# Attention in a convolution block: all eight key tiles of every second chunk transposed by DMA

### What is the reference?

```python
# x: (4, 128, 64, 64) f32; layer 0: group norm, single-head self-attention over 4096 positions, residual
h = group_norm(x, norm_w, norm_b)
qkv = jnp.einsum('bchw,dc->bdhw', h, qkv_w) + qkv_b[None, :, None, None]
q, k, v = jnp.split(qkv.reshape(B, 3 * C, N), 3, axis=1)
attn = jax.nn.softmax(jnp.einsum('bcn,bcm->bnm', q, k) * scale, axis=-1)
out = jnp.einsum('bnm,bcm->bcn', attn, v).reshape(B, C, H, W)
x = x + jnp.einsum('bchw,dc->bdhw', out, proj_w) + proj_b[None, :, None, None]
# layer 1: 3x3 convolution + batch norm + relu, a 3x3 convolution that gives offsets,
# a deformable 3x3 convolution, batch norm, residual, relu
```

### What does the change do?

The number of key tiles that go by DMA is 8, 7, 8, 7 for j = 0 to 3 and was 7 for each. For j = 0 and 2 the f32 transpose on TensorE, its two splits out of PSUM and their buffers are gone; the f16 split on ScalarE and GpSimd covers 1024 columns in place of 896, and the DMA transpose sixteen 128x128 blocks in place of fourteen. The counts in the waits follow the chunks that TensorE still transposes.

```diff
-DT = (7, 7, 7, 7)
+DT = (8, 7, 8, 7)
+TURNED = tuple(j for j in range(len(DT)) if DT[j] < 8)
...
-        PTh = [sb_in(l0, f"probsT_hi{j}", [128, KT - d, 128], F16) for j, d in enumerate(DT)]
-        PTl = [sb_in(l0, f"probsT_lo{j}", [128, KT - d, 128], F16) for j, d in enumerate(DT)]
+        PTh = [sb_in(l0, f"probsT_hi{j}", [128, KT - d, 128], F16) if j in TURNED else None for j, d in enumerate(DT)]
+        PTl = [sb_in(l0, f"probsT_lo{j}", [128, KT - d, 128], F16) if j in TURNED else None for j, d in enumerate(DT)]
...
                 if late2:
-                    after(act, "T", U - 1)
+                    k = (j + 2) % 4
+                if late2 and k in TURNED:
+                    after(act, "T", turned(T_, j - 1))
                     after(act, "av", U - 5)
-                    k = (j + 2) % 4
                     act.activation(PTh[k][:, :, :].rearrange("p m q -> p (m q)"), PS[:, 4 + j % 2, 0:CH - 128 * DT[k]],
                                    ACT.Copy).then_inc(s["hi"], 1)
                 if scores:
                     after(act, "nb", U + 1)
-                    after(act, "T", U - 3)
+                    if j in TURNED:
+                        after(act, "T", turned(T_, j - 3))
...
                 if late2:
-                    after(ve, "hi", U - 1)
                     k = (j + 2) % 4
+                if late2 and k in TURNED:
+                    after(ve, "hi", turned(T_, j - 1))
                     ve.tensor_tensor(PTl[k][:, :, :].rearrange("p m q -> p (m q)"), PS[:, 4 + j % 2, 0:CH - 128 * DT[k]],
                                      PTh[k][:, :, :].rearrange("p m q -> p (m q)"), ALU.subtract).then_inc(s["lo"], 1)
...
-            def transposes(U, j, bank):
+            def transposes(T_, U, j, bank):
                 after(pe, "exp", U + 1)
-                after(pe, "lo", U - 1)
+                after(pe, "lo", turned(T_, j - 1))
...
             def values(p, U, T_, j):
-                after(pe, "lo", U + 1)
+                if j in TURNED:
+                    after(pe, "lo", turned(T_, j + 1))
                 after(pe, "oc", U - 1)
...
-                    transposes(U - 2, (j + 2) % 4, 4 + j % 2)
+                    k = (j + 2) % 4
+                    if k in TURNED:
+                        transposes(T_ - (j < 2), U - 2, k, 4 + j % 2)
...
+def turned(tile, j):
+    whole, rest = divmod(j, len(DT))
+    return (tile + whole) * len(TURNED) + len([i for i in TURNED if i < rest])
```

More of the change, by code:

```diff
@@ L1185, in unit @@
                 if phase == T_QKV and j in QKV_STEP:
-                    after(pe, "lo", U - 2)
+                    after(pe, "lo", turned(T_, j - 2))
                     qkv(b + 1, t - T_QKV, QKV_STEP[j], 4 + (j + 1) % 2)
                 if b == 0 and phase in (0, 1) and j in Q_STEP:
-                    after(pe, "lo", U - 2)
+                    after(pe, "lo", turned(T_, j - 2))
                     if t == 0 and j == 2:
```

### Where does the old version spend its time?

One profiled execution on the slowest core, in us unless ns is written; L12 is line 12 of the kernel. 1 busy time (PEld: TensorE's weight loads), 2 busy tenths in 40 slices (PEclk: granted clock), 3 DMA queues, 4 the chain that ended last, 5 costly groups with the idle time before them and its releaser, 6 DMA issues.

```text
span 2362.9 us, 73188 instructions
## 1 busy us (share of the span) xinstructions
PE 2260.3 (96%) x26668; PEld 1824.9 (77%) x26668; DVE 1807.0 (76%) x3885; ACT 1800.0 (76%) x2968; POOL 1448.8 (61%) x1103
## 2 busy tenths in 40 slices
PE   5999999999999999999999999969898999999994
PEld 3777777777777777777777777758667999999994
DVE  7778877778877777887777777658776887887887
ACT  5788888888888888888888888823376777776776
POOL 4669656666655666665666666675134666666661
PEclk9999999999999999999999999979999999999997
DMA  3878898978998778998887777786034444343447
GB/s 102 197 171 168 174 183 163 176 175 169 184 185 153 176 176 174 176 165 151 168 180 178 175 175 175 175 252 196 18 82 130 133 123 127 115 119 107 130 127 288
DMA packets 1048759, 377.63 MB, mean 160 GB/s; under 512 B 975489, under 2 KB 1035522, under 8 KB 1040386
## 3 DMA queue, kind: packets, MB, share of 16 engines
q1 hardware_dynamic: 1048578, 375.35, 68.7%
HBM read 98.69 MB, written 41.68 MB: 59 GB/s over the span
## 4 chain that ended last, share of the span: by engine, by line
PE 54%; POOL 24%; issue 15%; DVE 3%; DMA 2%; ACT 1%; POOLq 1%; SPq 0%; DVEq 0%; ACTq 0%
POOL interp L525 12%; POOL probs_split L417 10%; PE psum L1133 9%; PE psum L1135 9%; PE psum L1134 9%; PE psum L1171 7%; PE psum L1173 7%; PE psum L1172 7%; PE psum L1288 2%; DMA probsT_dma<-probs_split 2%; PE psum L1157 2%; PE psum L1296 1%; PE psum L1278 1%; POOL col_hats L516 1%; POOL row_hats L511 1%
## 5 line engine op out<-in xcount | busy, mean ns | idle before, releaser
L417 POOL TENSOR_TENSOR probs_split<-probs,probs_split 128x896 f16<-128x896 f32 x512 | 966.6, 1888 | 523.4 <-ACT probs_split L588 523.4
L785 DVE TENSOR_REDUCE neg_max<-psum 128x1 f32<-128x1024 f32 x512 | 626.3, 1223 | 306.8 <-PE psum L1135 304.2
L585 ACT ACTIVATE probs<-psum,exp_bias 128x1024 f32<-128x1024 f32 x512 | 570.0, 1113 | 185.6 <-DVE exp_bias L787 184.9
L1171 PE MATMUL psum<-vT_hi,probsT_dma 128*128 128x129 f16 x3584 | 638.3, 221 | 9.2 <-DMA probsT_dma<-probs_split 9.1
L1173 PE MATMUL psum<-vT_hi,probsT_dma 128*128 128x129 f16 x3584 | 638.0, 219 | 0.0
L1172 PE MATMUL psum<-vT_lo,probsT_dma 128*128 128x128 f16 x3584 | 637.8, 218 | 0.0
L588 ACT ACTIVATE probs_split<-probs 128x896 f16<-128x896 f32 x512 | 486.5, 950 | 22.2
L525 POOL TENSOR_TENSOR interp<-row_hats,col_hats 128x360 f32<-128x360 f32 x384 | 295.3, 797 | 185.8 <-PE psum L1309 174.8
L1133 PE MATMUL psum<-k_hi,q_hi 128*128 128x512 f16 x1024 | 388.5, 379 | 4.2 <-DVE q_lo L908 2.5
L1135 PE MATMUL psum<-k_hi,q_lo 128*128 128x512 f16 x1024 | 388.5, 379 | 0.0
L1134 PE MATMUL psum<-k_lo,q_hi 128*128 128x512 f16 x1024 | 388.4, 379 | 0.0
(11 more groups left out here) (189 smaller groups left out, 4912.2 us busy)
## 6 DMA issues: line engine op xcount, KB each, us to landing
xt_windows<-xt_scratch SPq DMA_DIRECT2D x192, 320.0 KB
xt_scratch<-zeros_f SPq DMA_DIRECT2D x28, 576.0 KB, 4.2
probsT_dma<-probs_split SPq DMA_TRANSPOSE x512, 3.5
x_residual<-x SPq DMA_DIRECT2D x128, 64.0 KB, 2.4
x_scratch<-x_out SPq DMA_DIRECT2D x128, 64.0 KB, 2.1
x_rows<-x_scratch SPq DMA_DIRECT2D x32, 256.0 KB, 3.3
xt_scratch<-xt_stage SPq DMA_DIRECT2D x128, 64.0 KB
x_image<-x SPq DMA_DIRECT2D x3, 2048.0 KB, 9.0
```

The costliest lines, as they stand in the source:

```text
L417: po.tensor_tensor(PH[j][:, 1, :], P[:, j, 0:128 * DT[j]], PH[j][:, 0, :], ALU.subtract).then_inc(s["pl"], 1)
L585: act.activation(P[:, j, :], sc, ACT.Exp, bias=NB[:, par, j:j + 1]).then_inc(s["exp"], 1)
L785: ve.tensor_reduce(NM[:, par, j:j + 1], sc, AX.X, ALU.max, negate=True).then_inc(s["mx"], 1)
L1171: pe.matmul(dst, th, Vh[:, p, v, 0:129], start=n == 0, stop=False)
```

### How fast was the old version?

| | before |
|---|---|
| median of 3 runs | 2361.65 us (2361.01 to 2366.61) |
| profiled execution: its own time; span | 2364.74 us; 2362.9 us |
| TensorE busy over the span; 300 to 1500 us | 96%; 298 to 300 us of every 300 |
| granted TensorE clock, 300 to 1500 us | 1.00 |
| ScalarE, high part of one chunk (128x896) | 0.95 us |
| TensorE idle for the DMA transpose, 300 to 1500 us | 2.9 us in two waits |
| chunks in 1250 to 1500 us; in 600 to 900 us | 90; 102 |

### What happened to the run time?

Run time stayed within half a per cent, down by 0.39%.

| | before | changed |
|---|---|---|
| median of 12 runs | 2365.11 us (2359.31 to 2372.02) | 2355.72 us (2347.4 to 2362.34) |
| ratio | | 0.9961, 95% interval 0.995 to 0.9972 |
| span of the profiled execution | 2362.9 us | 2357.9 us |
| first to last chunk maximum on VectorE (all of attention) | 1491.0 us | 1482.1 us |

The account below looks back on a forecast made before the run. TensorE was taken to bound attention, hardly ever waiting for the DMA transpose. From 2361.65 us, 28 us were taken off and 4 us put back for waits and pipeline ends: about 2338 us, between 2328 and 2366.

Parts of the forecast that it names:

- The removal: In attention, one f32 transpose of 0.11 us leaves TensorE's stream in 256 of the 512 chunks: 28 us less.
- The lead: Eight-tile chunks in attention: spare time between DMA landing and TensorE's need, 2 us before, about 1 us remaining.
- The transfer: DMA transpose of the eight-tile chunks in attention: up to 0.5 us longer with eight tiles for seven.
- Only 4 us were put back: Allowance of 4 us for waits where an image's load crowds the queues and for the pipeline's two ends.
- The strongest way to the other side: DMA sets the pace through the first three images' 384 chunks: some 40 us added, 2400 us; slower given 0.14.
- The average: Average share of the DMA engines: from 0.75 to about 0.82.

### Why the gain was 9 us and not 24

The change did what it was meant to do, and the main cause of the small result is the lead, the time between a chunk's landing by DMA and TensorE's need of it. In quiet stretches it fell in the eight-tile chunks from 2.03 and 2.32 us to 0.98 and 1.16. Landings that come one to two us late were hidden by a lead of 2 us and are not by 1, and the waits behind the loads of the third and fourth image grew from 1.23 and 1.64 us to 2.83 and 2.88. In all TensorE's waits for the DMA grew from 6.4 to 17.4 us, and beside three of them its clock fell to 1.2 GHz, which cost about 6.5 us more: together 17.5 of the 19 us that attention lost of its 28. The last 1.6 us are not accounted for. All but half a microsecond was lost in the first two images, 7.4 us of it in the two tiles behind the loads of the third and fourth image.

That the lead is enough was shown without the added blocks: with the transposes left out, seven tiles by DMA as before and GpSimd made 0.9 us later, so that the leads were 0.77 and 0.74 us, 16 of the 22 us that this removal had gained were gone.

Step by step:

- The removal was to take one f32 transpose, 0.11 us of TensorE's stream, out of 256 chunks, 28 us: right. Sixteen quiet chunks went from 44.74 to 43.86 us, eight transposes at 0.11; the last image kept all of its 7 us. With the transposes left out and nothing added, the whole kernel took 2343.7 us, 0.9907 of the time before.
- The lead was to fall from 2 us to about 1: right as a number, and partly by luck. The transfer took about 0.24 us longer, where up to 0.5 had been put, and it was left out that a faster step makes the need come earlier: with the transposes kept on TensorE as spare work the leads were 1.22 and 1.49 us, 0.24 and 0.33 longer.
- Only 4 us were put back for waits where an image's load crowds the queues and for the pipeline's ends: this is the term that failed; attention gave back 19. The median landing of 3.5 us had been set against the lead, and the late landings were left out. They were in the trace of before: up to 5.2 us from 590 to 670 us, and up to 10.1 in all of attention (rows below). A lead of 1 us against a landing 1.7 us late is a wait; a lead of 2 was not. The landings of 10 us, behind an image's load, were waited for before as well, but for less.
- The strongest way to the other side was that the engines cannot move fifteen blocks for fourteen where their share is already 0.97: not what happened, though waits stand in such stretches. It was to hold through the first three images, and the third gave up only 0.5 of its 7 us. With GpSimd made 0.9 us later, at the old fourteen blocks, the kernel with the transposes left out went from 2343.7 to 2360.3 us. With the changed kernel's sixteen blocks and two images loaded in eight pieces of 256 KB in place of one of 2048 KB, it went from 2355.7 to 2343.6 us. The busy share had been read as load; in the changed kernel it reached 1.02, more than the engines' whole time, so it does not say how much they can still move. (The average was reckoned at 0.82, where 15/14 of 0.75 is 0.80; it measured 0.83 in the stretch that had 0.75.)

The landings of the DMA transposes before the change, from 590 to 670 us and from 45 to 1505 us:

```profile
DMA to landing us min/median/max: 3.4/3.5/5.2
...
DMA to landing us min/median/max: 3.4/3.5/10.1
```

What makes single landings late was tried on the last image, whose tiles run in a loop and which had no late landing in its steady part. Written out, with the same work, its instructions were fetched by DMA beside the transposes, 23 landings took over 4.3 us against one, and the image took 6.4 us more in one profiled execution. The Trainium skill, "Runtime: NRT & Kernel Launch", section "Instruction fetch mechanics", says that the sequencer fetches its program over a DMA queue of its own in blocks of 16 KiB, and that the cost is "mostly hidden". The trace agrees on the blocks (17 packets, 0.28 MB); the cost was not hidden here, where the transposes beside the fetches landed late and the lead was short.

What stays open: the longer chain with TensorE's transposes kept as spare work left the whole kernel's time as it was (ratio 1.0001), where 10 to 16 us more were expected. In its profiled execution attention took 5.9 us more than before, its waits 1.8 us more, and the part behind it 7.2 us less, for which no reason is known; so what the chain costs at the old step is not settled. That the late landings (over 4.3 us) fall on j = 2 in the changed kernel (29 of 54) and on j = 0 and 1 before (53 of 75) was seen and not explained. Sending the high part of an eight-tile chunk first gave a longer lead and fewer waits, 7.9 us, and 2350.2 us, less than expected and not clear of the changed kernel's time; a smaller cost of the two added blocks is not excluded.

### What carries over to other kernels?

When a change takes work off the bounding engine and lengthens the chain that feeds it, work out the lead twice, from both ends (the chain grows and the need comes earlier), and hold it against the latest landings of the trace and not against the median. A lead that falls inside the tail of late landings turns a hidden delay into waits, and the step off the bounding engine is then worth only what the feeding chain can keep up with. Where a large load shares the queue with such a chain, try it in pieces that each delay the chain by less than the lead: here two loads in pieces of 256 KB gave 12 us.

### What did the runs show of the hardware that was not expected?

- Instruction fetches delay DMA transposes. Quiet landings of the changed kernel lie between 3.4 and 3.8 us; beside the fetches of written-out tiles they reach 6.1 us, and 6.5 in the last image once it is written out too.
- A wait can cost more than its length: with the wait of 2.88 us that ended at 694.89 us the granted clock was 0.93 in the mean of 680 to 730 us, so that about 7 us passed at 1.2 GHz, 3.5 us of work; behind the wait of 1.64 us before the change it stayed at 2.4 GHz. The length of the wait alone does not tell: before the change a wait of 2.5 us at 68 us left the clock at 1.00, and in the changed kernel it fell beside one of 2.2 us at 66 us; so what the clock cost here holds for the one execution that was profiled. The Trainium skill, "TensorE: Matmul & The Clock Gate", section "HAM oscillation — how this bites in real kernels", describes this chain, a wait for a DMA and then matmuls at the half rate; the trace agrees in the three stretches where the clock fell, and with the loads in pieces it was 1.00 from 300 to 350 and from 680 to 730 us.
- The DMA's busy share is no measure of what is left: at 0.97 before, TensorE was busy throughout, and with the transposes left out and GpSimd made 0.9 us later it waited 21 us with the blocks unchanged.
